# Ten row buffers instead of six in the expert stage of a two-layer encoder

**Profiler page.** One profiled execution on the slowest core, in us unless ns is written; L12 is line 12 of the kernel. 1 busy time (PEld: TensorE's weight loads), 2 busy tenths in 40 slices (PEclk: granted clock), 3 DMA queues, 4 the chain that ended last, 5 costly groups with the idle time before them and its releaser, 6 DMA issues. The chain is left out here.

```text
span 1530.9 us, 45714 instructions
## 1 busy us (share of the span) xinstructions
PE 1313.0 (86%) x16549; PEld 1078.0 (70%) x16549; DVE 1081.7 (71%) x3442; ACT 842.5 (55%) x1570; POOL 831.6 (54%) x992
## 2 busy tenths in 40 slices
PE   1789999899999997399999989279999999879998
PEld 0367777777777785398999989057777777657776
DVE  6768988888898885355444444458778888567775
ACT  1267666667676765255555555035665566534444
POOL 4446877787887754566666666344444453012120
PEclk9899999999999998599999999569999999979999
DMA  5667766777677734122222221589899887212121
GB/s 174 218 185 210 230 207 207 221 222 220 194 217 214 215 106 157 59 59 59 60 60 60 58 57 54 140 240 253 252 258 265 253 243 223 76 58 73 63 89 42
DMA packets 183987, 239.26 MB, mean 156 GB/s; under 512 B 37744, under 2 KB 147184, under 8 KB 176608
## 3 DMA queue, kind: packets, MB, share of 16 engines
q1 hardware_dynamic: 164608, 209.51, 44.8%
q0 software_dynamic: 13024, 25.91, 7.1%
q10 hardware_dynamic: 6144, 1.06, 0.4%
HBM read 148.34 MB, written 87.00 MB: 154 GB/s over the span
## 5 line engine op out<-in xcount | busy, mean ns | idle before, releaser
L727 DVE TENSOR_REDUCE L_neg_max<-L_ps_mx 128x2 f32<-128x496 f32 (+1 forms) x768 | 490.8, 661 | 125.4 <-PE L_ps_mx L884 122.4
L594 ACT ACTIVATE L_p<-L_ps_sc 120x512 f32<-120x512 f32 (+1 forms) x768 | 419.4, 597 | 250.0 <-PE L_ps_sc L871 243.3
L884 PE MATMUL L_ps_mx<-stack_k,stack_q 118*128 118x248 bf16 (+1 forms) x2048 | 298.8, 250 | 49.7 <-DMA stack_q<-L_q_rows 37.1
L871 PE MATMUL L_ps_sc<-stack_q,stack_k 122*120 122x128 bf16 (+1 forms) x3072 | 299.5, 221 | 19.3 <-DMA stack_q<-L_mT 18.7
L871 PEld LDWEIGHTS L_ps_sc<-stack_q,stack_k 122*120 122x120 bf16 (+1 forms) x3072 | 238.1, 123 | 72.4 <-issue 33.5
L905 PE MATMUL L_ps_o<-L_p,L_v 120*18 120x128 f32 (+1 forms) x6144 | 221.7, 277 | 1.9 <-ACT L_o_sb L621 1.5
L884 PEld LDWEIGHTS L_ps_mx<-stack_k,stack_q 118*128 118x128 bf16 x2048 | 141.9, 100 | 109.4 <-DMA stack_q<-L_q_rows 42.8
L905 PEld LDWEIGHTS L_ps_o<-L_p,L_v 120*18 120x18 f32 (+1 forms) x6144 | 148.2, 98 | 37.7 <-issue 24.2
L1470 DVE TENSOR_TENSOR M_hT<-M_act_a,M_ps_g 128x384 f32<-128x384 f32 x135 | 74.8, 554 | 135.2 <-ACT M_act_a L1444 83.0
L1261 POOL DMA_INDIRECT routed_in<-R_xn,R_slot x128 | 127.1, 993 | 42.3 <-issue 35.2
L1393 POOL DMA_INDIRECT routed_out<-M_y,M_x x135 | 132.1, 978 | 28.6 <-issue 18.4
(11 more groups left out here) (197 smaller groups left out, 2226.0 us busy)
## 6 DMA issues: line engine op xcount, KB each, us to landing
L_q_rows<-L_q_parts_sb SPq DMA_DIRECT2D x192, 192.0 KB, 3.6
stack_q<-L_q_rows SPq DMA_DIRECT2D x192, 192.0 KB
stack_k<-L_k_rows SPq DMA_DIRECT2D x96, 372.0 KB
stack_k<-L_k_rows SPq DMA_DIRECT2D x96, 180.0 KB
L_k_rows<-L_k_parts_sb SPq DMA_DIRECT2D x32, 372.0 KB, 4.2
M_x<-routed_in SPq DMA_DIRECT2D x135, 66.0 KB
x<-L_out SPq DMA_DIRECT2D x32, 256.0 KB, 4.8
L_x<-routed_out POOLq DMA_DIRECT2D x32, 256.0 KB
```

The source lines that it names most:

```text
L594: nc.scalar.activation(p_t[t][u % 2][:, quarter * 4 * S:(quarter + 1) * 4 * S], ps_sc[n % NSC][0:KEYS[t], :], ACT.Exp).then_inc(sc_read, 1)
L727: nc.vector.tensor_reduce(neg_max[:, b, kk * HPB:(kk + 1) * HPB], v, AX.X, ALU.max, negate=True).then_inc(max_read, 1)
L871: last = mm(ps_sc[n % NSC][0:KEYS[t], j * S:(j + 1) * S], k_st[p][:, b // 2, h, b % 2, k0:k0 + KEYS[t]], q_st[p][:, b // 2, h, b % 2], sta ...
L884: last = mm(ps_mx[i % NMX][:, j * NK:(j + 1) * NK], q_st[p][0:TERM_TOP, b // 2, h, b % 2], k_st[p][0:TERM_TOP, b // 2, h, b % 2], start=Tr ...
```

**Starting point.**

| what | us |
|---|---|
| median of three runs | 1522.85 |
| the three runs | 1521.89, 1522.85, 1530.57 |
| span of the profiled execution, first to last instruction | 1530.9 |

**Computes.**

```
logits = router(hidden_states)                       # 8 experts
top_logits, idx = top_k(logits, 2)
scores = softmax(top_logits)
for e in range(8):
    a, g = split(x_rep @ w1[e].T)                    # 2 x 352 columns
    he = silu(a) * g @ w2[e].T                       # back to 128
    out += where(expert_ids == e, he, 0)
out = out * scores;  combined = out.reshape(N, 2, 128).sum(axis=1)
```

**Change tried.** Ten buffers of routed rows are allocated instead of six, with ten semaphores; a load waits for the scatter of the tile ten back; SyncE loads tile t + 6 in step t instead of tile t + 3; and the range of the steps begins at -6 instead of -4, so that the first loads have steps to stand in.

```diff
--- before.py
+++ after.py
@@ -1334,7 +1334,7 @@
-        NX, NY, NW, PIECES = 6, 4, 3, 16
+        NX, NY, NW, PIECES = 10, 4, 3, 16
@@ -1355,7 +1355,7 @@
         def run(step):
-            for t in range(-4, TILES + 4):
+            for t in range(-6, TILES + 4):
                 step(t)
@@ -1369,7 +1369,7 @@
             def step(t):
-                tl = t + 3
+                tl = t + 6
                 if has(tl):
                     if has(tl - NX):
                         sp.wait_ge(y_stored[(tl - NX) % NY], ((tl - NX) // NY + 1) * 16)
```

**Outcome.** Faster: a run takes 1.1% less time than it did.

The changed kernel takes 1509.89 us in the median of four runs (1505.08 to 1515.77), beside 1522.37 us for the kernel before in four runs of its own (1520.33 to 1530.57). The two medians are 12.5 us apart, a ratio of 0.9918. The ratio on record, with its interval, is 0.9891 (0.9846 to 0.9935): 16.6 us less, between 10 and 23. That is faster by about 1%, less than the 25 us forecast.

A forecast was written before the change was run, and what follows sets the result against it. TensorE was taken to bound the expert stage, held up by late row loads. Removing 305.0 - 277.7 = 27.3 us, or 22.8 without GpSimd's pause, was taken as 25: 1498 us, range 1491 to 1511.

The forecast's parts named there:

- The bound and the period: Expert stage: TensorE is the bound at 2.12 us per tile, so 131 periods take 277.7 us instead of 305.0.
- The waits: Expert stage: ten buffers remove all 24.1 us that TensorE's weight loads wait for routed tiles.
- the 3.2 us: Expert stage: rest of the 27.3 us loss, put down to one half-clock tile and shorter disturbances around waits.
- What is late next: Expert stage: after the change GpSimd, ScalarE and DVE stay under TensorE's 2.12 us per tile, so TensorE alone is the bound.
- The y ring: Four y buffers, scaling to landed scatter: 3.87 us of 8.48 available, 7.5 in GpSimd's pause, so it holds.
- Four more loads, the range, four semaphores, the addresses: Side effects at the stage's start, loops, end clearing and buffer placement: each taken as costing 0.
- The turn of 12.60 us: One row buffer, load issue to next load issue: 12.60 us against 12.72 for six periods, 21.2 for ten.
- From the profiled execution to the median run: Carrying 27.3 us from the profile to the median: 22.8 without GpSimd's irregular pause; 25 taken.
- rival (a): Expert stage: 13.4 us are TensorE's own pauses for instruction fetch and stay; gain 13.9, time 1509.0; chance 0.10.
- the other stages within 2 us: Sign of being right: stages outside the expert stage change by no more than 2 us.
- Rival (b): Expert stage: the load doesn't matter, or waits move to the y buffers; time 1522 to 1523; chance 0.05.
- Rival (c): Expert stage: granted clock falls under unbroken TensorE load, 1.6 us per tile; 30 such tiles give 1546; chance 0.03.

The follow-up runs named there:

- a1: The kernel before, measured again with no edit: ratio 1.0055 (1.0013 to 1.0097) to itself.
- c4: The kernel before a third time, no edit, executed once: 1541.46 us, expert stage 327.6 us, no ratio.
- b2: Kernel before with ten row buffers and nothing else, SyncE's lead of three steps kept: ratio 0.9867 to the kernel before.
- b3: Changed kernel with twenty row buffers instead of ten: ratio 0.9859 to the kernel before.
- c3: Changed kernel put back to six row buffers, keeping its lead of six steps and longer loop range: ratio 0.9998 to the kernel before.
- b1: Kernel before with five row buffers instead of six: 1592.91 us, ratio 1.0492 to the kernel before.
- six released measurements: Kernels with seven, eight, ten or twenty row buffers, in which TensorE waits for no load after the start: ratios 0.9859 to 0.9891.
- a3: Changed kernel with its ten buffers, but each load waiting for the scatter six tiles back: ratio 1.0036 to the kernel before.
- c1: Kernel before, six buffers, with GpSimd's scatter moved ahead of its copy of w2: ratio 0.9992 to the kernel before.
- c2: Kernel before with five buffers and GpSimd's scatter ahead of its copy of w2, executed once: 1595.07 us, no ratio.

**Why the prediction was right, and where it was not.**

- **The bound and the period.** Right. 131 periods at 2.12 us were forecast as 277.7 us and measured as 277.6, at a clock of 1.00.
- **The waits.** Right: all 24.1 us gone, and the 3.2 us beside them too. The stage fell by 26.6 us where 27.3 was the sum. The missing 0.7 lies at the start: from the first row load to transpose 3 it took 9.0 us instead of 8.2. That isn't the change's doing: the kernel before took 9.1 in a1 and 9.0 in c4.
- **What is late next.** Right: nothing. The y ring with four buffers held through GpSimd's pause.
- **Four more loads, the range, four semaphores, the addresses.** Priced at 0, and b2, b3 and c3 bear it out: none shows in the stage. From the last transpose to the next stage's first DMA, the stretch with the clearing of the semaphores, it took 962.91 - 950.82 = 12.09 us before and 941.66 - 929.56 = 12.10 now.
- **The turn of 12.60 us.** Right in its sign and for the choice of ten, wrong as a fixed number. Its second term held two later transposes with their waits; without waits it is 6.62 us and not 6.90, the whole turn 12.3 (1.83 + 6.62 + 0.84 + 3.0), and each microsecond by which every period grows adds two to the turn. The step that failed is "Transpose of tile 10 (660.60) to its DVE scaling (667.50): 6.90", read as a fixed latency. For more buffers it did no harm; for five it missed 20 us or more of the stage (b1).
- **From the profiled execution to the median run.** The step "a run without it gains 22.8", for a GpSimd pause that "looks irregular", has no ground: in all twelve profiles with the scatter behind the copy of w2, the scatter of tile 113 starts 3.47 us after its scaling, where 0.80 is usual. The 25 itself is not shown to be wrong for the stage. The gain there is 25.9 us from the profiles of the two kernels, 23.6 from all eleven, and 21.8 if c3 and c4 are left out; single profiles with the old wait put it between 16.6 and 29. The 8 us between the profiled span and the median are usual: in ten of the eleven batches of more than one run, the changed kernel's among them, the profiled execution was 3 to 11 us longer than the mean of the others. Where these microseconds lie stays unknown.
- **The total.** 1498 forecast, 1509.89 measured in the first four runs. That is inside the range of 1491 to 1511, but 8 us outside the 1494 to 1502 that the prediction gave for its own case, and within 1 us of the 1509.0 of rival (a), for which the range was widened. So that the number fell into the range is partly luck; what bears out the mechanism is the profile and not the time. The sign "the other stages within 2 us" failed: they differed by 5.4 and 4.3, and over all profiles their sum differs by up to 18. The six released measurements average a ratio of 0.9873, 19 us of 1522, against 22 to 26 from the profiles; the intervals of the ratios, some 8 us to either side, and the half per cent of a1 cover this difference, and no run settles it further.
- **Rival (a), pauses of TensorE's own.** Fell. Its 13.4 us at the rhythm of instruction fetch went with the others. The late DMAs do go with the packets of instruction fetch (see c4); that these make them late wasn't tried.
- **Rival (b).** Fell: a3 with the wait put back loses the gain. **Rival (c), the clock under full load.** Fell: 1.00 over 277.7 fully busy us. The prediction calls it "the second rival" in one place, and its "slices with TensorE at 99%" are digits of 9, which say 90% or more; the argument rested on the 14.8 us row.

**What to carry to other kernels.**

Add up the turn of a buffer, from the issue of its load to the event that frees it, and divide by the period of the bound engine. If the quotient is at the number of buffers (here 12.3 to 12.6 us over 2.12, so 5.8 to 5.9, with six buffers), the kernel runs at the mercy of every late DMA. In this kernel one buffer more was worth all that ten are. And look on the queue of the bound engine for what stands ahead of the work that frees the buffer: a wait there is counted again in the turn. Last, divide several profiles into parts before a difference of 1% outside the changed stage is given a cause.

**What was not expected of the hardware.**

- The number of late scatters differs between executions, 19 to 45 of 110 in five profiles of kernels with the wait six back, and loads are late with them, by 1.6 to 1.7 us in the case read closely.
- GpSimd stops for 2.83 us ahead of the scatter of tile 113, in twelve of the fourteen profiles, whatever the buffers. The row names VectorE's scaling, but in the profile of before that had ended at 908.17, 3.1 us ahead of the scatter at 911.29, so the cause is open. In c1 and c2, with the scatter first, this scatter is late too: 2.33 and 2.15 us behind its scaling, where 0.63 is usual.
- The same program measured against itself gave 1.0055, and its single runs in that batch went from 1497.46 to 1534.22 us.
